# Store before load in the sync engine's turn of a bulk copy, inside a two-layer graph network

## The diff under test

In the turn of a bulk unit `u` the sync engine issued the load of unit `u + 2`, which waits for the store of unit `u - 1` (same buffer), and then the store of `u`, which waits for its add. Now the store of `u` stands first. Transfers, buffers, adds and their engines are the same.

```diff
         def bulk_turns(sp, step):
             for u, _ in PLAN.get(step, []):
+                store_unit(sp, u)
                 load_unit(sp, u + NB - 1)
-                store_unit(sp, u)
```

## The computation

```python
h = jnp.maximum(_layernorm(x), 0.0)                 # x: 50000 x 256, 12500 edges
m = edge_weight[:, None] * (h @ W)[src]
x = x + relu(segment_sum(m, dst, 50000))            # layer 0
h = jnp.maximum(_layernorm(x), 0.0)
Q, K, V = h @ Wq, h @ Wk, h @ Wv                    # 8 heads of 32
score = einsum('ehd,ehd->eh', Q[dst], K[src]) / sqrt(32) + relu(efeat @ W1 + b1) @ W2 + b2
alpha = softmax of score over the edges of one dst
out = segment_sum(alpha[:, :, None] * V[src], dst, 50000)
return x + out @ Wo + bo
```

## Where the time went without the edit

| | |
|---|---|
| time, median of 3 runs | 892.07 us (888.3 to 898.99) |
| profiled execution | 894.77 us, span 893.0 us |
| granted clock, mean | 0.889 |
| busy: PE, DVE, ACT, POOL | 76%, 65%, 42%, 68% of the span |
| bulk loads (`bulk<-in_x`) | 65, 768 KB, median 5.3 us from issue to landing |
| bulk stores (`out_x<-bulk`) | 65, 768 KB, median 6.8 us from issue to landing |
| GpSimd's adds to bulk units | 44, 3496 ns each |
| chain that ended last | `DMA out_x<-bulk` 29% of the span |

### Its profile

One profiled execution on the slowest core, in us unless ns is written; L12 is line 12 of the kernel. 1 busy time (PEld: TensorE's weight loads), 2 busy tenths in 40 slices (PEclk: granted clock), 3 DMA queues, 4 the chain that ended last, 5 costly groups with the idle time before them and its releaser, 6 DMA issues.

```text
span 893.0 us, 11661 instructions
## 1 busy us (share of the span) xinstructions
PE 674.8 (76%) x3638; PEld 551.8 (62%) x3638; DVE 580.8 (65%) x1483; ACT 373.5 (42%) x745; POOL 606.8 (68%) x474
## 2 busy tenths in 40 slices
PE   1677777778778189868959598695877799999970
PEld 0455555555556178757848487685656688888750
DVE  6578777786778367857747466672688366668950
ACT  1545544454544086646637375573123122222100
POOL 5777777777773487775767767673455366777885
PEclk9987889987989679997979899797978799999995
DMA  6868988898887648778878797877776956667762
GB/s 191 239 198 238 294 257 251 254 294 280 254 267 239 220 146 282 242 234 275 254 238 258 246 289 242 270 225 219 218 229 217 172 100 132 143 146 158 156 144 79
DMA packets 104090, 196.20 MB, mean 220 GB/s; under 512 B 26330, under 2 KB 75149, under 8 KB 104030
## 3 DMA queue, kind: packets, MB, share of 16 engines
q1 hardware_dynamic: 60818, 134.96, 49.0%
q0 software_dynamic: 31808, 49.13, 22.4%
q10 hardware_dynamic: 11404, 11.36, 3.8%
HBM read 133.16 MB, written 77.47 MB: 236 GB/s over the span
## 4 chain that ended last, share of the span: by engine, by line
DMA 39%; POOL 24%; issue 15%; PE 15%; DVE 5%; SPq 1%; ACT 0%; POOLq 0%; DVEq 0%
DMA out_x<-bulk 29%; PE bank L956 12%; POOL store L428 9%; POOL x_ring L435 6%; POOL bulk L278 3%; DMA store<-in_x,src_gather 3%; POOL store L443 3%; POOL out_x L491 2%; PE bank L960 2%; DMA bulk<-in_x 2%; DMA x_rows<-x_ring 2%; DMA x_ring<-x_rows 1%; SPq L262 1%; DVE aT L753 1%; DVE store L942 1%
## 5 line engine op out<-in xcount | busy, mean ns | idle before, releaser
L278 POOL TENSOR_TENSOR bulk<-bulk,bo_all 128x1536 f32<-128x1536 f32 x44 | 153.8, 3496 | 105.1 <-DMA bulk<-in_x 104.8
L753 DVE TENSOR_TENSOR_SCAN aT<-flags,aT,bank 128x512 f32<-128x512 bf16 (+1 forms) x96 | 115.2, 1241 | 48.3 <-PE bank L960 48.2
L491 POOL DMA_INDIRECT out_x<-store,out_scatter x98 | 101.2, 1033 | 54.8 <-DVE store L942 29.9
L428 POOL DMA_INDIRECT store<-in_x,src_gather x98 | 106.3, 1084 | 34.8 <-issue 29.6
L956 PE MATMUL bank<-W_sb,aT 128*128 128x256 f32 x392 | 108.4, 425 | 27.7 <-DVE x_ring L761 27.7
L714 DVE BATCH_NORM_STATS2 st<-store 128x6 f32<-128x256 f32 x196 | 68.4, 410 | 90.9 <-DMA store<-in_x,src_gather 57.3
L435 POOL DMA_INDIRECT x_ring<-in_x,out_scatter x98 | 103.6, 1057 | 29.9 <-issue 28.6
L443 POOL DMA_INDIRECT store<-x_rows,slot_gather x98 | 103.5, 1056 | 26.7 <-issue 25.4
L956 PEld LDWEIGHTS bank<-W_sb,aT 128*128 128x128 f32 x392 | 78.9, 212 | 46.0 <-issue 35.7
L956 PE MATMUL bank<-Wq_sb,stage 128*128 128x256 f32 x392 | 93.7, 382 | 8.7 <-ACT stage L594 8.6
L956 PE MATMUL bank<-Wk_sb,store 128*128 128x256 f32 x392 | 98.0, 395 | 0.9 <-DVE stage L832 0.9
(11 more groups left out here) (152 smaller groups left out, 1175.3 us busy)
## 6 DMA issues: line engine op xcount, KB each, us to landing
bulk<-in_x SPq DMA_DIRECT2D x65, 768.0 KB, 5.3
out_x<-bulk SPq DMA_DIRECT2D x65, 768.0 KB, 6.8
x_rows<-x_ring SPq DMA_DIRECT2D x24, 512.0 KB, 3.6
x_ring<-x_rows POOLq DMA_DIRECT2D x24, 512.0 KB, 7.1
x_ring<-x_rows ACTq DMA_DIRECT2D x21, 512.0 KB, 5.9
flags<-cont_b SPq DMA_DIRECT2D x48, 128.0 KB, 4.9
stage<-in_src SPq DMA_DIRECT2D x24, 196.0 KB
stage<-in_eattr SPq DMA_DIRECT2D x12, 256.0 KB, 7.0
```

What stands on the lines that cost most here:

```text
L278: engine.tensor_tensor(v, v, bob[:, None, :].to_broadcast([P, BR, D]), ALU.add).then_inc(badd[name], 1)
L428: pool.indirect_dma_start(slot(t), None, x, bass.IndirectOffsetOnAxis(ap=sg_i[:, t:t + 1], axis=0)).then_inc(xs_in[q % 4], 16)
L491: pool.indirect_dma_start(out, bass.IndirectOffsetOnAxis(ap=out_i[:, t:t + 1], axis=0), slot(t), None, bounds_check=N - 1, oob_is_err=Fals ...
L753: ins = nc.vector.tensor_tensor_scan(aT[q % 2][:, c, 0:n], flg[q % 4][:, 0:n], bank[c][:, 0:n], first, ALU.mult, ALU.add)
```

## A guess before measuring

The prediction took the bulk copy, with one store in flight at a time, to bound the edge stage. From 892 us it took 39 for faster bulk units and 8 for the flag wait: 845, forecast as 847 us, range 831 to 872.

## Timing with the edit

Run time went down by 5.1%.

With the store ahead of the load the kernel took 847.66 us (median of 4 runs, 843.7 to 850.64) against 893.09 us before, a ratio of 0.9486 (95% interval 0.9413 to 0.9558). The prediction said 847 us, with a range of 831 to 872.

A forecast was written before the change was run, and what follows sets the result against it.

The forecast's parts named there:

- The bulk copy sets the pace of the scores stage, and the gain lies there: Edge stage, about 325 to 633 us: bulk stores of 6.7 us, one every 7.1 us, set the pace; adds do not.
- One store in flight at a time is the limit, and two overlapping stores are the gain: Sync engine, edge stage: it waits for the previous unit's store; storing right after the add lets two overlap, 6.2 us a unit.
- A buffer's round of load 5.3, add 3.5 and store 6.8 us: Bulk buffers: with issue, a round takes 16.5 us for three buffers, 5.5 us a unit.
- The DMA engines would want 6.0 us a unit (0.84 of 7.1), so 6.2 us: Edge stage: DMA engines busy 0.84 at 7.1 us a unit want about 6.0; the forecast took 6.2 us.
- 0.9 us a unit (7.1 to 6.2), or 39 us in the scores stage: Seven units per four quads: 49.7 us falls to 43.4; over 25 quads 39 us, within VectorE's 51.5 us of waits.
- The 8 us wait for flags goes: End of softmax: seven units left, 43 us against some 58 us of softmax, so VectorE's 8.1 us wait disappears.
- Nothing in the first stage: First stage: bulk units come at most one a quad and loads two units ahead can stand a delay; no gain.
- The other side: more overlap starves the gathers and open rows: Edge stage: VectorE's 18.8 and 29.1 us waits grow by half, bulk keeps 7.1 us: 916 us; slower by over 1%, 0.02.

## Looking back

### Why the prediction was right, and which step of it was wrong

The main cause: with the load first, the sync engine issued a pair (load, then store 0.38 us later) and could not go on before the transfer that lands last, the store, had landed, 6.8 us after its issue. That wait set the pace of the bulk copy at 7.4 us a unit of 768 KB, and VectorE, whose adds stand in the same program as its work for TensorE, waited 51.5 us for bulk loads. With the store first, the store lands after 4.4 us, mostly before the next add is done, and the sync engine no longer waits for the pair's last landing. The pace became 6.1 us a unit. The sync engine's wait for stores fell from 266.8 to 14.3 us and the scores stage from 340.4 to 297.3 us. With the store first, but a wait for the whole last pair (its load too) put into the changed kernel, it took 865.69 us. So of 45 us, the order within the pair brings 27.5 us while pairs still go out one at a time (893.18 to 865.69; by the interval of the ratio 22 to 32 us), and not waiting for the pair another 18 us (865.69 to 847.66).

- *The bulk copy sets the pace of the scores stage, and the gain lies there.* Right: with the new order in that stage alone the kernel took 850.45 us.
- *One store in flight at a time is the limit, and two overlapping stores are the gain.* Wrong; this is the step that failed. With the changed order and a wait that never lets two stores overlap, the kernel took 851.04 us against 847.66, a difference inside the runs' scatter, and the sync engine spent 14.1 us in that wait. What the change took away was the wait for a store that moves behind a load. The prediction read the 6.8 us as the store's own duration; it was what a store takes in second place, behind a load; in first place the same store took 4.4 us, and 4.3 us when pairs still went out one at a time.
- *A buffer's round of load 5.3, add 3.5 and store 6.8 us.* The landings changed places, to 6.4 us for the load and 4.4 us for the store. The sum of the two is 10.8 us, against 12.0 us from the medians of the same stretch before (5.2 and 6.8), so the round stays below the pace. Buffers are no limit that shows: with a fourth one, store first, the kernel took 844.45 us.
- *The DMA engines would want 6.0 us a unit (0.84 of 7.1), so 6.2 us.* The pace came out at 6.1 us, yet the reasoning does not hold: from 330 to 590 us the busy share went from 0.82 to 0.86 while the bytes went from 258 to 303 GB/s. The busy share holds time that depends on the order of transfers and is no floor for the bytes.
- *0.9 us a unit (7.1 to 6.2), or 39 us in the scores stage.* Measured 43.1 us in the profiles; VectorE's waits for bulk loads gave back 45.8 of their 51.5 us. That the sum came out is partly luck. The 7.1 us were read from two rows of the chain, and the pace before was 7.4 us, so the change was worth 1.3 us a unit. Over 44 units that would be 57 us. But before the change the stage ended with 42 bulk adds done and after it with 44, and the two more take back 12 to 15 us.
- *The 8 us wait for flags goes.* It went, but softmax and wait together gained only 5.0 us (65.4 to 60.4), as the softmax itself took 3 us more. The last bulk add now starts at 626.5 us, 31.7 us before the last stage, in place of 687.4 us.
- *Nothing in the first stage.* Right: with the old order kept in the first stage alone the kernel took 850.45 us against 847.66, inside the runs' scatter.
- *The other side: more overlap starves the gathers and open rows.* VectorE's wait for open rows rose from 29.1 to 44.1 us, 15 us in a stage that gained 43. So the danger was small in this arrangement. With a fourth buffer it was larger: with the store first the wait was 53.5 us, at 844.45 us in all, and with the load first 66.3 us in an execution of 878.16 us. That kernel's four runs took 834.71 to 878.16 us, and only the longest has a trace, so what the wait costs there is not shown.

What now ends the scores stage is mostly GpSimd: from 330 to 590 us it is busy 209.4 of 260 us, the small gaps before its gathers of `x_rows` (`L443`) come to another 21.1 us, and it waits 27.3 us for bulk loads. By engine the chain that ended last is, after the change:

```profile
POOL 34%; PE 24%; issue 20%; DMA 11%; DVE 8%; ACT 1%; POOLq 0%; SPq 0%; DVEq 0%; ACTq 0%
```

The 11% for DMA were 39% before.

Why second place costs a store more than a load was not isolated: a store behind a load landed 0.38 + 6.8 = 7.2 us after the pair began, a load behind a store 0.37 + 6.4 = 6.8 us. The Trainium skill, page "DMA: Bandwidth & Descriptors", section "Anatomy of one DMA — SWDGE (gpsimd) path", says of transfers that GpSimd issues that most of their fixed cost is the receipt that confirms the last write, and that it is heaviest for HBM. The bulk transfers here are issued by the sync engine, so that the rule holds for them is an assumption. By it a store that goes first has its receipt while the load still moves, and one that goes last shows it in full. The traces agree in direction (6.8 against 7.2 us), and no run here takes the receipt alone.

### What to carry to other kernels

In a queue that streams load, compute, store, look at which transfer the issuing engine waits for, and where that transfer stood on the queue. Its landing time depends on its place (a store took 4.4 us in first place and 6.8 us in second), so a wait for the second of a pair costs the whole pair, while a wait for the first can cost next to nothing (851.04 against 847.66 us here). When the issuing engine waits for landings and hardly for compute (266.8 against 6.7 us before this change), try the store ahead of the load before spending memory on a buffer. And do not read the cost of a wait from two rows of a chain: here they said 7.1 us a unit where the mean was 7.4.

### What the runs showed of the hardware that was not expected

- Of two 768 KB transfers issued 0.4 us apart on one queue, the first landed after 4.4 us (store) or 5.2 us (load), the second after 6.8 us (store) or 6.4 us (load). The page "DMA: Bandwidth & Descriptors" of the Trainium skill, section "Queues, rings and completion order", says that each DMA engine consumes the descriptors of one ring in order, though a later one may finish its write before an earlier one. The traces before and after agree with the first part, in that the second of a pair landed later in the median. It is a matter of pairs, and not of the order of calls alone: with four buffers and the load first, where the next store often went out only after a wait for its add, loads took 6.6 us and stores 5.7.
- The DMA busy share is a poor measure of what is left: 0.82 at 258 GB/s with the load first, 0.82 at 281 GB/s with the store first and one pair at a time, 0.86 at 303 GB/s with the store first and no wait for the pair. The middle one, 330 to 590 us:

```profile
330.00:590.00 260.00, 225.64 (x1306) 198.39 (x1304) 171.06 (x525) 158.78 (x324) 196.60 (x111) 0.95 0.82 281
```

- With four buffers and the load first the time scattered from 834.71 to 878.16 us in four runs, and with the store first from 842.9 to 845.57 us. In the longest run with the load first the DMA engines went from 0.38 busy to 0.97 within 40 us. What decides between the runs with the load first stays open.
